# Second attention: eight heads' values in two PSUM banks read out at once, two shared banks, four fetched batches, the first group's queries at the front

## What was changed

The values of a step are written by one function into two banks (four heads each) and read out by one set of three VectorE instructions over all eight heads. The bank comes from the shared ring, which has two banks now. The fetched rows have four buffers, and the fetches of a fifth batch stand ahead of the first normalization. The first group's x and eight query fills all stand in the first step of the loop. On VectorE the row maxima and the read-out come ahead of the tail items, and the combine behind them.

```diff
-RING1 = 3
+RING1 = 2
+NF1 = 4
@@ work1
-    head += fills(group, heads.get(rel, ""))
-    if rel == 3:
-        tail += fills(group, "q5")
-    if rel == 6:
-        tail += fills(s // 8 + 2, "x")
-    if rel == 7:
-        tail += fills(s // 8 + 2, "q0")
+    if s == -18:
+        tail += fills(0, "x q0 q1 q2 q3 q4 q5 q6 q7")
+    if group >= 1:
+        head += fills(group, heads.get(rel, ""))
+        if rel == 3:
+            tail += fills(group, "q5")
+    if s // 8 + 2 >= 1:
+        if rel == 6:
+            tail += fills(s // 8 + 2, "x")
+        if rel == 7:
+            tail += fills(s // 8 + 2, "q0")
@@ attention1
-    fetched = sb("fetched", [P, 2, K0, D])
+    fetched = sb("fetched", [P, NF1, K0, D])
-    T_BANK, M_BANK, PV = psum[:, 0:2, :], psum[:, 2:4, :], psum[:, 4, :]
-    SHARED = [psum[:, 5 + n, :] for n in range(RING1)]
+    T_BANK, M_BANK, PV = psum[:, 0:2, :], psum[:, 2:4, :], psum[:, 4:6, 0:4 * (HD + 1)]
+    SHARED = [psum[:, 6 + n, :] for n in range(RING1)]
@@ tensor
-            def values(s, part):
+            def values(s):
...
-                if 2 * s + part:
-                    pe.wait_ge(s_att, 2 * s + part)
-                for i in range(4):
-                    h = 2 * (4 * j + i) + part
-                    o, q = PV[:, i * (HD + 1):(i + 1) * (HD + 1)], lane(part, i)
-                    last_ = nc.tensor.matmul(o, probs[:, s % 3, q], v_x[:, par, b % GB, h, :], start=True, stop=True)
+                if s:
+                    pe.wait_ge(s_att, s)
+                for part in range(2):
+                    for i in range(4):
+                        h = 2 * (4 * j + i) + part
+                        last_ = nc.tensor.matmul(PV[:, part, i * (HD + 1):(i + 1) * (HD + 1)], probs[:, s % 3, lane(part, i)],
+                                                 v_x[:, par, b % GB, h, :], start=True, stop=True)
                 last_.then_inc(s_pv, 1)
...
                 if 0 <= s - 1 < NP:
-                    values(s - 1, 0)
+                    values(s - 1)
                 for item in tail:
                     shared(item)
-                if 0 <= s - 1 < NP:
-                    values(s - 1, 1)
@@ vector
-                nc.vector.tensor_scalar(den[:, part, :], o[:, :, HD], TINY, None, ALU.max).then_inc(s_den, 1)
+                nc.vector.tensor_scalar(den[:, :, :], o[:, :, :, HD], TINY, None, ALU.max).then_inc(s_den, 1)
...
-                dst = att[:, j, :].rearrange("p (i n d) -> p i n d", n=2, d=HD)[:, :, part, :]
-                nc.vector.tensor_tensor(dst, o[:, :, 0:HD], rden[:, part, :].unsqueeze(2).broadcast_to([P, 4, HD]),
+                dst = att[:, j, :].rearrange("p (i n d) -> p n i d", n=2, d=HD)
+                nc.vector.tensor_tensor(dst, o[:, :, :, 0:HD], rden[:, :, :].unsqueeze(3).broadcast_to([P, 2, 4, HD]),
                                         ALU.mult).then_inc(s_att, 1)
...
+                if 0 <= s + LM1 < NP:
+                    maxima(s + LM1)
+                if 0 <= s - 1 < NP:
+                    attention_out(s - 1)
+                for item in tail:
+                    shared(item)
                 b = combined1(s)
                 if b is not None:
                     combine(b)
-                if 0 <= s + LM1 < NP:
-                    maxima(s + LM1)
-                if 0 <= s - 1 < NP:
-                    attention_out(s - 1, 0)
-                for item in tail:
-                    shared(item)
                 if s % 8 == 4 and 1 <= (s + 12) // 8 < G:
                     statistics((s + 12) // 8)
-                if 0 <= s - 1 < NP:
-                    attention_out(s - 1, 1)
@@ gpsimd
-                if b >= 2 and k == 0:
-                    pool.wait_ge(s_whole, b - 1)
+                if b >= NF1 and k == 0:
+                    pool.wait_ge(s_whole, b - NF1 + 1)
...
-            for b in range(GB):
+            for b in range(GB + 1):
                 for k in range(K0):
                     fetch(b, k)
             normal(0)
...
                     for k in (0, 1) if at % 2 == 0 else (2, 3):
-                        fetch(g * GB + at // 2, k)
+                        if g * GB + at // 2 > GB:
+                            fetch(g * GB + at // 2, k)
```

More of the change, by code:

```diff
@@ L527, in attention1 @@
     s_den, s_rden, s_att = sem("den"), sem("rden"), sem("att")
-    s_fetch, s_add, s_whole = [sem("fetch0"), sem("fetch1")], sem("add"), sem("whole")
+    s_fetch, s_add, s_whole = [sem(f"fetch{n}") for n in range(NF1)], sem("add"), sem("whole")
     def lane(part, i):
@@ L543, in _ @@
                 if g >= 2:
-                    sp.wait_ge(s_pv, 2 * (8 * (g - 2) + 8))
+                    sp.wait_ge(s_pv, 8 * (g - 2) + 8)
                 for n in range(2):
@@ L587, in maxima @@
                 last_.then_inc(s_mm, 1)
-            def values(s, part):
+            def values(s):
                 b, j = divmod(s, 2)
                 par = b // GB % 2
[L592 to L595, removed]
-                if 2 * s + part:
-                    pe.wait_ge(s_att, 2 * s + part)
-                for i in range(4):
-                    h = 2 * (4 * j + i) + part
-                    o, q = PV[:, i * (HD + 1):(i + 1) * (HD + 1)], lane(part, i)
-                    last_ = nc.tensor.matmul(o, probs[:, s % 3, q], v_x[:, par, b % GB, h, :], start=True, stop=True)
+                pe.wait_ge(s_exp, s + 1)
+                if s % 8 == 0:
+                    pe.wait_ge(s_vals[par], 32 * (s // 16 + 1))
+                if s:
[5 more added lines that the diff above has]
+                                                 v_x[:, par, b % GB, h, :], start=True, stop=True)
                 last_.then_inc(s_pv, 1)
@@ L625, in shared @@
                     b, j = divmod(n, 2)
-                    pe.wait_ge(s_att, 2 * n + 2)
+                    pe.wait_ge(s_att, n + 1)
                     for m in range(4):
@@ L657, in exponentials @@
                 if s >= 3:
-                    act.wait_ge(s_pv, 2 * (s - 3) + 2)
+                    act.wait_ge(s_pv, s - 2)
                 pair = T_BANK.rearrange("p a n -> p (a n)")
@@ L696, in combine @@
             def combine(b):
-                dve.wait_ge(s_fetch[b % 2], 64 * (b // 2 + 1))
+                dve.wait_ge(s_fetch[b % NF1], 64 * (b // NF1 + 1))
                 x_b = x_all[:, b * D:(b + 1) * D]
@@ L701, in combine @@
                         dve.wait_ge(s_add, 3 * b + k)
-                    last_ = nc.vector.scalar_tensor_tensor(x_b, fetched[:, b % 2, k, :], chosen["share"][:, b, k:k + 1], x_b,
+                    last_ = nc.vector.scalar_tensor_tensor(x_b, fetched[:, b % NF1, k, :], chosen["share"][:, b, k:k + 1], x_b,
                                                            ALU.mult, ALU.add)
@@ L746, in maxima, with attention_out @@
                                         negate=True).then_inc(s_max, 1)
-            def attention_out(s, part):
+            def attention_out(s):
                 b, j = divmod(s, 2)
-                u = 2 * s + part
-                dve.wait_ge(s_pv, u + 1)
-                o = PV[:, 0:4 * (HD + 1)].rearrange("p (a b) -> p a b", b=HD + 1)
-                nc.vector.tensor_scalar(den[:, part, :], o[:, :, HD], TINY, None, ALU.max).then_inc(s_den, 1)
[L754 to L757, removed]
+                dve.wait_ge(s_pv, s + 1)
+                o = PV.rearrange("p n (i d) -> p n i d", d=HD + 1)
+                nc.vector.tensor_scalar(den[:, :, :], o[:, :, :, HD], TINY, None, ALU.max).then_inc(s_den, 1)
+                dve.wait_ge(s_den, s + 1)
+                nc.vector.reciprocal(rden[:, :, :], den[:, :, :]).then_inc(s_rden, 1)
+                dve.wait_ge(s_rden, s + 1)
+                if s >= 2:
                     bank, n = place[("att", s - 2)]
                     dve.wait_ge(s_full[bank], n + 1)
-                dst = att[:, j, :].rearrange("p (i n d) -> p i n d", n=2, d=HD)[:, :, part, :]
-                nc.vector.tensor_tensor(dst, o[:, :, 0:HD], rden[:, part, :].unsqueeze(2).broadcast_to([P, 4, HD]),
+                dst = att[:, j, :].rearrange("p (i n d) -> p n i d", n=2, d=HD)
+                nc.vector.tensor_tensor(dst, o[:, :, :, 0:HD], rden[:, :, :].unsqueeze(3).broadcast_to([P, 2, 4, HD]),
                                         ALU.mult).then_inc(s_att, 1)
@@ L808, in fetch @@
             def fetch(b, k):
-                if b >= 2 and k == 0:
-                    pool.wait_ge(s_whole, b - 1)
-                nc.gpsimd.indirect_dma_start(fetched[:, b % 2, k, :], None, rows_y,
+                if b >= NF1 and k == 0:
+                    pool.wait_ge(s_whole, b - NF1 + 1)
+                nc.gpsimd.indirect_dma_start(fetched[:, b % NF1, k, :], None, rows_y,
                                              bass.IndirectOffsetOnAxis(ap=chosen["row"][:, b, k:k + 1],
-                                                                       axis=0)).then_inc(s_fetch[b % 2], 16)
-            for b in range(GB):
```

(2 more changed lines are left out.)

## The program it belongs to

```python
# x: (32, 128, 128); B=32 batches, S=128 tokens, D=128
x = x + L0_xattn(layernorm(x), ctx, ctx)          # 16 heads of 8
x = x + L0_ffn(layernorm(x))                      # 32 experts, top 4: out[t] = sum_k share[t,k] * y[t,k]
x = x + L1_xattn(layernorm(x), ctx, ctx, mask)    # the stage of the change
x = x + L1_ffn(layernorm(x))                      # 8 experts, top 2, and a shared one

def L1_xattn(q, k, v, m):                         # H=16, HD=64
    Q, K, V = heads(q @ Wq) * m, heads(k @ Wk) * m, heads(v @ Wv) * m
    p = softmax(Q @ K.T / 8) * m
    p = p / (sum(p) or 1)
    return merge_heads(p @ V) @ Wo
```

## The kernel as it stood

| what | before |
|---|---|
| TensorE busy over the span | 989.0 us (71%) |
| VectorE busy over the span | 754.1 us (54%) |
| TensorE busy, 800 to 850 / 1000 to 1050 us | 42.61 / 43.13 us of 50 |
| granted clock there | 0.97 / 0.97 |
| VectorE busy, same stretches | 30.75 / 31.83 us |
| ScalarE busy, same stretches | 17.23 / 16.26 us |
| exponential (L660) x64 | 1024 ns each |
| att_t copy (L684) x64 | 597 ns each |
| read-out of one half (L753, L755, L761) | 157, 178, 425 ns |
| row maxima (L745) x64 | 1222 ns each |
| query fill: ScalarE L674, VectorE L735 | 597, 687 ns |
| first indirect fetch of the stage | at 686.3 us |

### One profiled run, no edit

One profiled execution on the slowest core, in us unless ns is written; L12 is line 12 of the kernel. 1 busy time (PEld: TensorE's weight loads), 2 busy tenths in 40 slices (PEclk: granted clock), 3 DMA queues, 4 the chain that ended last, 5 costly groups with the idle time before them and its releaser, 6 DMA issues. The chain is left out here.

```text
span 1388.7 us, 27064 instructions
## 1 busy us (share of the span) xinstructions
PE 989.0 (71%) x10014; PEld 766.0 (55%) x10014; DVE 754.1 (54%) x1923; ACT 583.3 (42%) x965; POOL 594.8 (43%) x550
## 2 busy tenths in 40 slices
PE   1478888765764661999504788888888998372998
PEld 1356666542221221999502567676767777371886
DVE  3456555525775563555224566566566654167665
ACT  1166566656663651666401333333233333111554
POOL 1267676654677473444456244243241100020454
PEclk9878788856887785999856899999999999555999
DMA  4211111008557458677551031322421300100001
GB/s 132 80 59 48 48 55 62 26 10 276 202 223 243 183 220 240 194 203 202 177 214 38 20 135 49 124 79 80 142 85 71 124 2 2 38 1 0 8 23 30
DMA packets 112061, 143.97 MB, mean 104 GB/s; under 512 B 14325, under 2 KB 93090, under 8 KB 105794
## 3 DMA queue, kind: packets, MB, share of 16 engines
q1 hardware_dynamic: 73026, 110.68, 23.8%
q0 software_dynamic: 8192, 16.79, 4.0%
q10 hardware_dynamic: 30720, 14.82, 3.7%
HBM read 76.60 MB, written 65.40 MB: 102 GB/s over the span
## 5 line engine op out<-in xcount | busy, mean ns | idle before, releaser
L811 POOL DMA_INDIRECT fetched_a<-rows_y,chosen_row x128 | 122.1, 954 | 199.1 <-DVE x_all L702 162.0
L601 PE MATMUL psum<-v_x_a,probs_a 128*128 128x65 f32 x1024 | 149.4, 288 | 51.5 <-DVE att_a L761 44.5
L438 POOL TENSOR_TENSOR p_lo_a<-probs_a,p_hi_a 128x1024 f16<-128x1024 f32 x64 | 136.2, 2129 | 86.6 <-ACT p_hi_a L297 86.3
L601 PEld LDWEIGHTS psum<-v_x_a,probs_a 128*128 128x128 f32 x1024 | 130.9, 198 | 73.8 <-DVE att_a L761 58.2
L1386 POOL DMA_INDIRECT rows_x<-rows_r,index_r x128 | 136.5, 1067 | 75.6 <-DVE index_r L1291 38.7
L745 DVE TENSOR_REDUCE negmax_a<-psum 128x8 f32<-128x1024 f32 x64 | 78.2, 1222 | 50.3 <-PE psum L585 36.4
L1541 POOL TENSOR_TENSOR h_lo_t<-hidden_t,h_hi_t 96x512 f16<-96x512 f32 x48 | 55.4, 1153 | 90.6 <-ACT h_hi_t L1513 90.6
L1887 POOL TENSOR_TENSOR w_lo_f<-weighted_f,w_hi_f 128x512 fp32r<-128x512 f32 x40 | 51.8, 1296 | 93.8 <-ACT w_hi_f L1829 93.8
L354 DVE TENSOR_REDUCE negmax_a<-psum 128x8 f32<-128x1024 f32 x64 | 78.3, 1223 | 24.4 <-PE psum L168 24.2
L674 ACT ACTIVATE q_a_a<-psum 128x512 f16<-128x512 f32 x64 | 38.2, 597 | 120.8 <-PE psum L620 99.7
L296 ACT ACTIVATE probs_a<-psum 128x1024 f32<-128x1024 f32 x64 | 65.5, 1023 | 44.8 <-PE psum L152 44.7
(11 more groups left out here) (339 smaller groups left out, 3109.8 us busy)
## 6 DMA issues: line engine op xcount, KB each, us to landing
values<-v_out_r SPq DMA_DIRECT2D x16, 1040.0 KB
v_x_a<-values SPq DMA_DIRECT2D x16, 1040.0 KB
keys<-k_out_r SPq DMA_DIRECT2D x16, 1024.0 KB
listed_t<-rows_x SPq DMA_DIRECT2D x96, 128.0 KB, 2.4
rows_y<-result_t ACTq DMA_DIRECT2D x48, 256.0 KB, 2.3
k_a_a<-keys SPq DMA_DIRECT2D x16, 512.0 KB
k_b_a<-keys SPq DMA_DIRECT2D x16, 512.0 KB
q_pad_a<-narrow_q SPq DMA_DIRECT2D x64, 64.0 KB
```

The source lines that it names most:

```text
L438: nc.gpsimd.tensor_tensor(p_lo[:, s % RING0, :], probs[:, s % NPR, :], p_hi[:, s % RING0, :], ALU.subtract).then_inc(s_plo, 1)
L601: last_ = nc.tensor.matmul(o, probs[:, s % 3, q], v_x[:, par, b % GB, h, :], start=True, stop=True)
L811: nc.gpsimd.indirect_dma_start(fetched[:, b % 2, k, :], None, rows_y, bass.IndirectOffsetOnAxis(ap=chosen["row"][:, b, k:k + 1], axis=0)). ...
```

## A guess before measuring

TensorE was taken to set the pace of the second attention's 64 steps. 1385.7 us less 15 (19 over the fill steps, less 4 in the last group) and less 9 ahead of the first step gave 1362 us, range 1340 to 1381.

## Timing with the edit

The kernel now needs 5.4% more time.

The kernel got slower: 1461.8 us (median of 10 runs, 1452.12 to 1474.1) against 1385.1 us before (10 runs), a ratio of 1.054 with a 95% interval of 1.050 to 1.059. The ratio leaves out one of the ten runs, 1474.1 us, which lies more than 1.5% above the fastest. The profiled execution took 1452.94 us, its span is 1451.2 us, 62.5 us more than that of before.

A forecast was written before the change was run, and what follows sets the result against it.

The forecast's parts named there:

- TensorE's wait for the read-out: Second attention: 102.7 us, nearly all of TensorE's idle time, spent waiting for VectorE to read the single value bank; would go.
- a new wait for the exponential: Odd steps, after the att transposes: about 1.85 us of ScalarE work, one 0.6 us query fill hiding it, 1.2 us idle.
- a pair of steps (one batch) stays near 12.0 us: Second attention: a pair has 1.45 us idle against about 1.0 before, with no combine showing; 11.86 us before.
- costs 3.5 us in eight steps, for want of a third shared bank: At the x transposes and closely following fills: two shared banks instead of three cost some 3.5 us in eight steps.
- the combine ahead of the read-out: First 46 steps: VectorE's 1.51 us combine before its first read-out, every other step, explains about 6.8 us a step.
- the gain that was booked for the steps with query fills: Fill steps of the second attention: 6.4 us a step against 6.8, about 19 us gained.
- the second group's transposes and the first step come 9 us sooner: Ahead of the first step: four-deep fetch and early queries bring the second group's normalization and transposes about 9 us forward.
- The way to the other side: Exponential's and two banks' stalls add up every step: 1.2 us more in 64 steps against 24 gained, about 1392; slower 0.08.

## Looking back

### Why the prediction was wrong

It forecast 1362 us (1340 to 1381), faster with a chance of 0.80; the kernel takes 1461.8 us.

**The main cause.** Issuing all eight heads' values in one run took the four heads that stood behind the tail items, 1.11 us of matmuls, out of the place where they kept TensorE at work while ScalarE and VectorE turned the tail items around. With the values put back into two halves, the second behind the tail, and VectorE's read-out behind its own tail items, the kernel took 1404.4 us, which gives back 57 of the 77 us lost. With no fetches inside the loop (the 28 later batches then add old rows) the same two moves brought 1385.9 us down to 1343.9 us. With both moves the waits of the scores for the exponential fell from 27.1 to 7.1 us, which is what the four heads' matmuls cover. The two moves were not run apart, so how much of the 57 us is VectorE's order is not shown. Eight steps cost 58.04 us in the new order and 48.75 us in the old one without fetches: 4.9 us of the difference are stalls, 4.4 us are matmuls at the lower clock.

**That TensorE's wait for the read-out goes: right, but it was worth less than was read.** The 102.7 us that were taken for nearly all of TensorE's idle time count weight loads and matmuls one on top of the other. TensorE was idle 58.0 us in the 64 steps before, and its matmuls waited 44.5 us of them for the read-out; after, 0.9 us. All its idle time in the 64 steps rose to 109.0 us.

**That a new wait for the exponential comes in odd steps, 1.2 us, and a pair of steps (one batch) stays near 12.0 us: right for a quiet pair.** The wait is 0.94 us in the quiet steps and such a pair takes 11.87 us. It held for one pair in four: without fetches the four pairs of eight steps take 16.80, 11.87, 13.28 and 16.09 us, and next to the x item the same wait grew to 1.69 us.

**That the x item (the transposes of x for the next group, with the query fills close behind) costs 3.5 us in eight steps, for want of a third shared bank: this term failed, and it is most of the loss against the kernel before.** Four pairs at 11.87 us would be 47.5 us, and eight steps without fetches take 58.04 us: 10.6 us, three times as much. The term added stalls one by one. They come in twos (0.94 then 1.27 us; 1.30 then 1.69 us), and behind each two the clock falls to its lower level (a granted clock of 0.50, 1.2 instead of 2.4 GHz): the output projection took 3.75 us in place of 1.95. The mean over 860 to 1060 us is 0.92 against 1.00 in the old order, both without fetches. The Trainium skill (TensorE: Matmul & The Clock Gate, What's actually happening) says that "the default state is throttled, and activity releases the throttle"; the trace agrees, with 1.00 where TensorE was busy 181.10 of 200 us and 0.92 where it was busy 167.17. Busy time does not order the clocks strictly, though: with the halves put back and no fetches it was busy 177.36 us at 0.93, and the kernel before 170.69 us at 0.94. The 1.27 us stall had not been seen at all: the low half of the last query, which VectorE computes and the row maxima need, waits behind the combine, which the change moved to the end of the step before, and the statistics. And two banks are no cause by themselves: the kernel before with two instead of three took 1383.6 us. Whether a third one would help the new order is not shown.

**That the combine ahead of the read-out makes the old steps take 6.8 us: wrong.** The kernel before without the fetches, its combines all in place, took 1330.6 us and 6.1 us a step (48.75 in eight). What lengthened the steps was the fetches: leaving them out shortened the 64 steps of the old order from 416.5 to 380.6 us. So the gain that was booked for the steps with query fills, some 19 us, wasn't there to be had by moving the combine.

**What was left out, and is by size the largest miss: the fetches as a load on others.** The prediction puts GpSimd's indirect fetches inside the loop at nothing. Its terms make eight steps 51.5 us (four pairs at 12.0 us and 3.5 us); the kernel after takes 68.1 us, and 58.0 us without the fetches, so 10.0 us of the 16.6 us are theirs and 6.5 us are the order's. Inside a burst of fetches what waits for TensorE's row maxima is held: after, the 18 reductions inside bursts start 64.2 us late in sum, before, the 38 inside bursts 29.2 us, and those outside bursts at most 0.04 us each. The trace of before had it: the first reductions of the loop started 2.9 to 6.0 us late with "remote" as the releaser. Leaving the fetches out gave 76 us in the new order and 54 us in the old, so 22 of the 77 us are theirs by the medians. In the 64 steps it is 59.5 against 35.9 us; the rest of the old order's share lies ahead of the first step, so the profiled executions as a whole give 60 and 61 us, and the 22 us are the less certain figure. Two fetched buffers instead of four, which cut the bursts of ten to at most four, gave 7 us (1454.5 us), no more than the runs scatter: shorter bursts met more reductions, 15 instead of 13 with a wait over the same stretch.

**That the second group's transposes and the first step come 9 us sooner: right in kind, and larger.** The transposes came 20.1 us sooner (737.35 instead of 757.44 us), and 12.6 us of it reached the first values (761.0 instead of 773.6 us).

**The way to the other side, 1392 us,** had the exponential's and the banks' stalls adding up in every step, and named the clock without a price. Its sum doesn't come out: 1.2 us more in 64 steps, less 24 us gained, is 1438 us. The quiet pair between the x items is as fast as before; the order's loss sits in the two pairs around x and is nearly doubled by the clock, and the fetches come on top. The 1392 us are short by 70 us.

### What to carry to other kernels

Ask of every piece of work on the busiest engine what the other engines do while it runs; a piece that waits on nobody can be the cover for a round trip, and merging it with its twin can uncover the trip even where it takes away a wait. Look for the places where two stalls follow each other closely: here the matmuls behind them ran at the lower clock, and both have to be counted. And when an engine off the critical path gets leave to run ahead, look at whether the others' waits lengthen during its bursts before calling it free.

### What was not expected of the hardware

While GpSimd issues indirect DMAs back to back (0.95 us each, 0.30 apart), VectorE's and ScalarE's waits for TensorE can last until the burst ends. In the kernel after that is up to 8.9 us behind the end of the row maxima's matmuls in bursts of ten, and 2.1 to 2.3 us in most bursts of two and four; in the loop of the kernel before it is 1.1 to 3.1 us, and over half of the reductions in bursts aren't late. It doesn't hold everything, nor always to the end: the reduction at 933.50 us below began 3.26 us late, 6.7 us ahead of its burst's end. And inside the burst from 720.5 to 748.1 us of the kernel before, ScalarE took its query copies promptly from 730.59 to 737.84 us, and then waited 12.77 us for the next; in each case looked at, scores or row maxima, TensorE's 64-row matmuls, had been issued in between. TensorE's own records in the kernel after look untouched:

```profile
929.85 0.39 PE L590 MATMUL psum<-k_a_a,q_a_a 64*128 64x128 f16 x8
930.17 2.00 PE L605 MATMUL psum<-v_x_a,probs_a 128*128 128x65 f32 x16
...
933.50 1.23 DVE L748 TENSOR_REDUCE negmax_a<-psum 128x8 f32<-128x1024 f32 x1 [4.16 <-remote]
...
941.29 0.17 DVE L755 TENSOR_SCALAR den_a<-psum 128x8 f32<-128x8 f32 x1 [6.56 <-remote]
```

The values end at 932.2 by the record, and their read-out starts at 941.29, 1.1 us behind the burst's end. The Trainium skill (Perfetto Trace Analysis, Summary: the profiler window per engine type) says that a TensorE end in the profile is an estimate; this agrees with it, as here the waiters tell more than the end does. Whether the matmuls, their semaphores or the feeding of instructions are held stays open, and so does whether GpSimd's issuing or the transfers that it starts do it: no run told them apart. Nor did one set the fall of the clock apart from the stalls that come before it.
